# Unread bf16 products in TensorE's gaps, in an eight-layer sequence kernel

### What does this kernel compute?

```python
x = x + _L0_attn_ref(_layernorm(x), ...)   # two-way state-space scan, 256 channels, 16 states
x = x + _L0_ffn_ref(_layernorm(x), ...)    # 16 experts + shared, grouped top-2 gate
x = x + _L1_attn_ref(_layernorm(x), ...)   # 16 heads of 64, relative bias
x = x + _L1_ffn_ref(_layernorm(x), ...)    # dense layer + top-2 of 8 LoRA experts
x = x + _L2_attn_ref(_layernorm(x), ...)   # 16 heads of 8, rotary, causal
x = x + _L2_ffn_ref(_layernorm(x), ...)    # rotary attention, norm, top-2 of 8 experts (GELU), norm
x = x + _L3_attn_ref(_layernorm(x), ...)   # memory layer: F = retention*F + coef*outer(v, k); y = (W_LTM + F) q
x = x + _L3_ffn_ref(_layernorm(x), ...)    # top-2 of 8 experts, SiLU gate, LoRA folded into the weights

def _layernorm(x, axis=-1, eps=1e-05):
    m = jnp.mean(x, axis=axis, keepdims=True)
    v = jnp.var(x, axis=axis, keepdims=True)
    return (x - m) / jnp.sqrt(v + eps)
```

### What does the change do?

A helper issues n bf16 products with the bf16 identity as the stationary operand and its first column repeated 512 times as the moving one, into a PSUM bank; nothing reads what they write. They are put at the start of the stage-closing blocks, before and behind the transposes of the norms, between the last experts' up and gate products of tile 2, before the memory layer's turns, one by one (32 of them) behind each attention's qkv products, before the turns of the maxima's parts, and in the LoRA layer behind the dense products. For the maxima's turns the wait for `split` now comes after the bank is taken instead of before. No operation of the other engines is changed.

```diff
@@ -162,6 +162,7 @@
 
         @block.tensor
         def _(pe):
+            idle_products(PS[3], 4)
             for s in sems[1::5]:
                 pe.sem_clear(s)
 
@@ -187,6 +188,11 @@
 
     def bc(ap, shape):
         return ap.to_broadcast(shape)
+
+    def idle_products(bank, n):
+
+        for _ in range(n):
+            nc.tensor.matmul(bank, ident_b, bc(ident_b[:, 0:1], [P, SEQ]), start=True, stop=True)
 
     def norm_tiles(st, tag, src, dst, dst_t, rms=False, gain_t=None, gain=None, shift=None, extra=None,
                    transposed=True, beside=lambda sp: None):
@@ -248,10 +254,12 @@
             if transposed:
                 @block.tensor
                 def _(pe):
+                    idle_products(PS[5], 8)
                     for j in range(NJ):
                         pe.wait_ge(normed, j + 1)
                         bank = PS[7] if j * P < HALF else PS[6]
                         nc.tensor.transpose(bank[:, j * P:(j + 1) * P], dst[:, j, :], ident).then_inc(turned, 1)
+                    idle_products(PS[5], 3)
 
                 @block.scalar
                 def _(act):
@@ -383,7 +391,7 @@
             due[i] = next(streams[i], None)
 
     def norm_parts(st, tag, src, dst, small, at, dst_t=None, banks=None, rms=False, sq=None, gain_t=None, gain=None,
-                   shift=None, after=None):
+                   shift=None, after=None, spare=None, idle=0):
 
         s_stats, s_mv, s_rstd = small
         ch, normed, turned = st.sem(f"{tag}_chain"), st.sem(f"{tag}_normed"), st.sem(f"{tag}_turned")
@@ -440,6 +448,9 @@
         def tensor(pe):
             if dst_t is None:
                 return
+            if idle:
+                yield at - 1.0
+                idle_products(spare, idle)
             yield at + 3.6
             for j in range(NJ):
                 pe.wait_ge(normed, j + 1)
@@ -867,6 +878,8 @@
                 last = nc.tensor.matmul(place("up", i), up_part(i), XT[:, :], start=True, stop=True)
                 if both:
                     last.then_inc(hid, 1)
+                    if i == 2:
+                        idle_products(DOWN[1], 16)
                     last = nc.tensor.matmul(place("gate", i), w_gate[:, i * P:(i + 1) * P], XT[:, :], start=True, stop=True)
                 last.then_inc(hid, 1)
                 if i >= 1:
@@ -984,6 +997,7 @@
                     yield at + 8.0 + 1.5 * k
                     if k == 0:
                         pe.wait_ge(cp, NJ)
+                        idle_products(PS[7], 20)
                     if i == 1:
                         pe.wait_ge(kn, 1)
                     else:
@@ -1136,7 +1150,8 @@
         SMALL = (stats, mv, rstd)
         Y = st.sb("Y", [P, NJ, D])
         freed = st.sem("x_taken")
-        ln1 = norm_parts(st, "ln1", XN, Y, SMALL, 0.0, dst_t=XT, banks=(PS[5], PS[4]), gain=W("g1"), shift=W("be1_2"))
+        ln1 = norm_parts(st, "ln1", XN, Y, SMALL, 0.0, dst_t=XT, banks=(PS[5], PS[4]), gain=W("g1"), shift=W("be1_2"),
+                         spare=PS[7], idle=10)
         comb2, comb2_t = st.sb("comb2", [P, NJ, E2]), st.sb("comb2_t", [E2, SEQ])
         comb3, comb3_t = comb2, comb2_t
         shared = ExitStack()
@@ -1146,11 +1161,12 @@
             moe2 = experts_parts(box, "x2", gate2, ln1.ready, None, None, W("b1_2"), None, None, W("b2_2", E2), E2,
                                  FF // P, comb2, comb2_t, Y, 7.4, 2.0, stream=w2)
         ln2 = norm_parts(st, "ln2", Y, XN, SMALL, 73.0, gain=W("g2"), shift=W("be2_2"))
-        ln3 = norm_parts(st, "ln3", XO, XN, SMALL, 79.0, dst_t=XT, banks=(PS[5], PS[4]), after=(freed, 1))
+        ln3 = norm_parts(st, "ln3", XO, XN, SMALL, 79.0, dst_t=XT, banks=(PS[5], PS[4]), after=(freed, 1), spare=PS[4], idle=24)
         shared = ExitStack()
         with shared:
             memo = memory_parts(Box(st, shared), ln3.ready, XO, Y, 84.0)
-        ln4 = norm_parts(st, "ln4", XO, XN, SMALL, 132.0, dst_t=XT, banks=(PS[5], PS[4]), after=(memo.added, 1))
+        ln4 = norm_parts(st, "ln4", XO, XN, SMALL, 132.0, dst_t=XT, banks=(PS[5], PS[4]), after=(memo.added, 1),
+                         spare=PS[7], idle=10)
         shared = ExitStack()
         with shared:
             box = Box(st, shared)
@@ -1188,7 +1204,7 @@
         pieces.tensor, pieces.scalar, pieces.gpsimd, pieces.vector = tensor, scalar, gpsimd, vector
         return pieces
 
-    def rope_parts(st, tag, ready, w_qkv, bias, half, tiles4, banks, at, again):
+    def rope_parts(st, tag, ready, w_qkv, bias, half, tiles4, banks, spare, at, again):
 
         vals, parts, qkv, rot, tmp = tiles4
         pj, qcp, vcp, ch, split_off, whole, blank = (
@@ -1219,6 +1235,9 @@
             pe.wait_ge(ready, 2)
             for j in range(NJ):
                 nc.tensor.matmul(banks[j][:, 0:3 * D], XT[:, j * P:(j + 1) * P], w_qkv, start=True, stop=True).then_inc(pj, 1)
+            for i in range(32):
+                yield at + 2.0 + 0.46 * i
+                idle_products(spare, 1)
 
         def scalar(act):
             for j in range(NJ):
@@ -1383,8 +1402,10 @@
                         turn(s)
                 if s % PER == 2 and 1 <= s // PER <= NGR:
                     g = s // PER - 1
+                    to = take("Q", g)
+                    idle_products(to, 4)
+                    to = to.bitcast(BF16)
                     pe.wait_ge(split, g + 1)
-                    to = take("Q", g).bitcast(BF16)
                     view = parts_q[:, :, :].rearrange("p (j r) s -> p j (r s)", j=NJ)
                     for pair in range(2):
                         for j in range(NJ):
@@ -1571,8 +1592,9 @@
         for tag, w_qkv, bias, half, causal, w_o, add_to, bias_o in (
                 ("a2", W("qkv2"), None, False, True, W("o2"), X, None),
                 ("a3", W("qkv3"), W("bqkv3"), True, False, W("o3"), XN, W("bo3"))):
-            ln = norm_parts(st, f"{tag}_ln", X, XN, SMALL, at, dst_t=XT, banks=(RING[1], RING[0]), after=before)
-            rope = rope_parts(st, tag, ln.ready, w_qkv, bias, half, raw, RING, at + 6.0, bool(layers))
+            ln = norm_parts(st, f"{tag}_ln", X, XN, SMALL, at, dst_t=XT, banks=(RING[1], RING[0]), after=before,
+                            spare=WEIGH, idle=10)
+            rope = rope_parts(st, tag, ln.ready, w_qkv, bias, half, raw, RING, WEIGH, at + 6.0, bool(layers))
             head = head8_parts(st, tag, rope, heads, causal, O, RING, WEIGH, at + 26.0, u)
             back = back_parts(st, f"{tag}_pb", head, O, ot[:, 0, :], w_o, add_to, RING, head.end + 0.5, bias=bias_o)
             layers += [ln, rope, head, back]
@@ -2124,6 +2146,7 @@
                     for j in range(NJ):
                         nc.tensor.matmul(PS[2][:, j * P:(j + 1) * P], XT[:, j * P:(j + 1) * P], W("W_T"),
                                          start=(j == 0), stop=False, skip_group_check=True)
+                    idle_products(PS[3], 12)
                     pe.wait_ge(gated, 1)
                     for j in range(NJ):
                         last = nc.tensor.transpose(PS[1][:, j * P:(j + 1) * P], gh[:, j, :], ident)
```

### Where does the old version spend its time?

How to read it: one execution, slowest core, us unless ns; L and a number is a source line. 1 busy time by engine, 2 the same in 40 slices (tenths; PEclk the granted TensorE clock), 3 DMA queues, 4 the chain that set the end, 5 groups by cost and what they waited for, 6 DMA issues and landing times. The chain is left out here.

```text
span 5827.0 us, 66154 instructions
## 1 busy us (share of the span) xinstructions
PE 4465.4 (77%) x20260; PEld 2125.4 (36%) x20260; DVE 3741.8 (64%) x8628; ACT 2689.7 (46%) x5056; POOL 1428.7 (25%) x1580
## 2 busy tenths in 40 slices
PE   4687786977779777697777878688786877869777
PEld 2143243432434224442244422344233442344334
DVE  5667846678466784558755687555865568556554
ACT  2255443654436453264442654435543454426442
POOL 3613510145110440106401063010630116201100
PEclk8888887988879888898888987789887988989678
DMA  4311210123101220013200132001320013201000
GB/s 138 123 45 60 97 55 4 51 66 96 44 4 51 80 94 32 3 51 101 80 26 16 48 102 74 21 22 48 102 74 14 34 47 102 75 2 51 1 26 6
DMA packets 150403, 315.44 MB, mean 54 GB/s; under 512 B 16192, under 2 KB 24896, under 8 KB 150000
## 3 DMA queue, kind: packets, MB, share of 16 engines
q1 hardware_dynamic: 150016, 310.82, 16.8%
HBM read 307.55 MB, written 3.21 MB: 53 GB/s over the span
## 5 line engine op out<-in xcount | busy, mean ns | idle before, releaser
L743 POOL TENSOR_TENSOR heads_work<-heads_work,heads_c_all 128x512 f32<-128x512 f32 x384 | 493.1, 1286 | 586.0 <-DVE heads_work L777 584.3
L1458 ACT ACTIVATE heads_prob<-BANKS 128x512 f32<-128x512 f32 (+3 forms) x768 | 380.5, 517 | 282.6 <-PE BANKS L1355 278.9
L710 PE MATMUL BANKS<-heads_work,WF 128*128 128x512 f32 x768 | 481.8, 715 | 37.3 <-POOL heads_work L743 33.4
L205 POOL TENSOR_TENSOR rstd<-rstd,WF 128x4 f32<-128x4 f32 x24 | 24.2, 1006 | 1668.4 <-DVE rstd L223 1668.4
L1355 PE MATMUL BANKS<-heads_parts_kT,heads_parts_qT 64*128 64x512 bf16 (+3 forms) x768 | 237.5, 364 | 82.1 <-DVE heads_nmax L1485 45.6
L2097 DVE CUSTOM_DVE_ANT_0 attn_biased<-BANKS,attn_toep 128x512 f32<-128x512 f32 x384 | 262.6, 685 | 42.6 <-PE BANKS L1995 38.2
L1485 DVE TENSOR_REDUCE heads_nmax<-BANKS 128x1 f32<-128x512 f32 x384 | 248.5, 681 | 57.4 <-PE BANKS L1355 57.2
L2076 ACT COPY attn_probt<-BANKS 128x512 f32<-128x512 f32 x384 | 223.8, 583 | 126.2 <-PE BANKS L2002 123.8
L2068 ACT ACTIVATE attn_prob<-attn_biased,attn_nmax 128x512 f32<-128x512 f32 x384 | 280.2, 730 | 1.1 <-DVE attn_nmax L2097 0.9
L1482 DVE CUSTOM_DVE_ANT_0 BANKS<-BANKS,WF 128x384 f32<-128x384 f32 (+3 forms) x512 | 243.3, 504 | 45.5 <-PE BANKS L1355 42.4
L768 DVE TENSOR_TENSOR BANKS<-BANKS,m_du 128x512 f32<-128x512 f32 x256 | 179.0, 699 | 140.7 <-PE BANKS L702 128.2
(11 more groups left out here) (917 smaller groups left out, 10703.0 us busy)
## 6 DMA issues: line engine op xcount, KB each, us to landing
heads_c_all<-bc_rows SPq DMA_DIRECT2D x384, 256.0 KB, 3.2
heads_b_all<-bc_rows SPq DMA_DIRECT2D x192, 256.0 KB, 3.6
attn_toep<-bias_line SPq DMA_DIRECT2D x96, 448.0 KB, 4.4
last_x_w<-in_w SPq DMA_DIRECT2D x48, 512.0 KB, 3.4
s_c_all<-bc_rows SPq DMA_DIRECT2D x64, 256.0 KB, 3.4
yheads_c_all<-bc_rows SPq DMA_DIRECT2D x64, 256.0 KB, 3.3
s_b_all<-bc_rows SPq DMA_DIRECT2D x32, 256.0 KB, 3.7
yheads_b_all<-bc_rows SPq DMA_DIRECT2D x32, 256.0 KB, 3.6
```

The costliest lines, as they stand in the source:

```text
L710: nc.tensor.matmul(SUM, ident, work[:, m % RW, :], start=(n == 0), stop=(n == NS - 1)).then_inc(acc, 1)
L743: nc.gpsimd.tensor_tensor(work[:, m % RW, :], work[:, m % RW, :], c_all[:, m % RC, :], ALU.mult).then_inc(rd, 1)
L1458: nc.scalar.activation(prob[:, i % PR, lo:hi], bank("T", i)[:, lo:hi], ACT.Exp).then_inc(exped, 1)
```

### How long did it take before?

| what | value |
|---|---|
| median of 3 runs | 5826.28 us |
| profiled execution | 5828.95 us, span 5827.0 us |
| TensorE (PE) busy | 4465.4 us, 77%, 20260 products |
| VectorE (DVE) busy | 3741.8 us, 64% |
| ScalarE (ACT) busy | 2689.7 us, 46% |
| GpSimd (POOL) busy | 1428.7 us, 25% |
| mean granted TensorE clock | 0.849 of full speed |

### What was expected?

The prediction took TensorE at its lower clock or VectorE's norm and gate chains to set the pace where the change acts. Eight passes at 12 us give 96 us, so 5730 us, 8 times in 10 between 5650 and 5805.

### Faster or slower?

Change in run time: -0.33%.

The changed kernel takes 5811.01 us (median of 8 runs, 5800.84 to 5813.95) against 5829.09 us for the kernel before in the same comparison: ratio 0.9967, 95% interval 0.9956 to 0.9978. That is 18 us, or 0.3%, less.

A forecast was written before the change was run, and what follows sets the result against it.

The forecast's parts named there:

- The clock would come back earlier behind the gaps: TensorE behind idle gaps, where the granted clock is 0.50: the products should bring an earlier return to 2.4 GHz for f32 work.
- About 60 us per pass at the low clock would halve and give back 30 us of TensorE's time: Stretches with TensorE full at 0.50, such as in the second attention: about 60 us per pass, halved at full clock.
- The products would fit the waits: About 250 products per pass at 0.36 us, up to 90 us, nearly all in waits; eight to ten per norm gap.
- Of 30 us regained per pass, 12 would lie on the path: Per pass, 12 of TensorE's 30 us regained shorten the chain, since VectorE holds much of the rest.
- one general discount for VectorE: Over the whole pass: only 12 of 30 us taken as gain, since VectorE holds much of the rest.
- wait for the top-2 chain whatever the clock: Last experts' second gate product: held by VectorE's top-2 chain at either clock; no separate size given.
- the way to a slower kernel: Products still queued when data arrive delay the chain: 22 us against 12 regained, about 5,910 us; chance of slower 0.09.
- some warmth is lost again: Part of the regained clock is lost again; no place or size given.
- VectorE holds the rotary part and the attentions: Rotary part: VectorE busy 1.43 of 1.50 with TensorE idle, so VectorE holds much of the regained time; no separate size.
- the forecast's 96 us: Whole kernel: total gain from eight passes at 12 us each, giving about 5,730 us.

### Why was the prediction wrong?

The prediction counted on a faster kernel, 5730 us with a range of 5650 to 5805 us; it came out at 5811.01 us against 5829.09 us, ratio 0.9967. The direction was right and the size five times too large. Point by point:

- **The clock would come back earlier behind the gaps.** Right. The mean granted clock rose from 0.849 to 0.909, and TensorE's real work at 1.2 GHz fell from 120 to 68 us per pass, worked out from the two traces.
- **About 60 us per pass at the low clock would halve and give back 30 us of TensorE's time.** Mis-sized. The fall is 52 us, and TensorE's real work became 20 us per pass shorter (551 to 531 us). In the memory layer, where products were meant to help too, the work at 1.2 GHz hardly changed (32.6 to 32.4 us) and neither did the layer (90.0 to 89.8 us).
- **The products would fit the waits.** They were sized at 0.36 us each, but follow each other in 0.23 us at the full clock. For the three larger norms they fit: the transposes' wait for VectorE fell from 165.0 to 17.1 us and did not turn into lateness. Ahead of the second experts a gap of 8.7 us got ten of them, with a few more at the end of the block before, and they ended 2.99 us before the data in every pass. In two of six passes the clock fell in that gap; there two up products took 3.76 us, as before the change, and the layer 63.5 us, against 61.0 us in the other four and 62.9 us before. No kernel with this gap filled was run.
- **Of 30 us regained per pass, 12 would lie on the path.** This step failed, and most of all by a term that was missing: a pass became only 3.6 us shorter. The forecast counted the gains, took one general discount for VectorE, and put what the products take back, as lateness or as warmth lost later, at nothing. Two such losses, of about 2 and 3 us per pass, were there. With both taken out the real work was 18 us per pass shorter and the pass about 7 us; the share of 12 in 30 was thus near the mark, which may be luck.
- **First loss, the main one with the second: products in front of ready work.** The last experts' second gate product was said to wait for the top-2 chain whatever the clock. With the norm heated that chain starts sooner, and the product's operand was there at 1674.45 us; the 16 unread products held TensorE until 1676.80 us. With those 16 alone taken out the kernel took 5794.23 us, 17 us less, and the layer 60.9 us instead of 62.7 us. The danger itself, TensorE working in order, stood in the prediction, as the way to a slower kernel, but not in the sum.
- **Second loss: warmth spent early is missing late.** In the first experts TensorE runs ahead, idles 2.70 us instead of 0.50 us for VectorE's gate weights, and falls to 1.2 GHz for the first of the steps that close the layer: 1.91 us instead of 1.05 us for eight products, and 43.2 us instead of 40.3 us for the layer. With that norm's 11 products alone taken out the kernel took 5795.37 us, 16 us less, and the layer 40.2 us; with the gap filled by 12 more the layer took 41.1 us and the kernel 5801.84 us. The prediction said that some warmth is lost again, but gave it no price.
- **VectorE holds the rotary part and the attentions.** Right. Without any unread product in the heads stage the two small attentions took 279.1 us per pass, with them 277.1 us, for 10.2 us less of TensorE's time. VectorE was busy 106 and 120 us in them either way. Yet these products pay: without them the kernel took 5834.37 us, more than the changed kernel's 5811.01 us, though its ten runs spread from 5821.43 to 5867.46 us.

The main cause of the small gain is therefore that the unread products took back much of what they gave, in two places: with both taken out the kernel took 5778.93 us against 5825.76 us for the kernel before in the same comparison, ratio 0.9920, interval 0.9901 to 0.9939. That is a gain of 47 us, of which the changed kernel had 18 us. About half of the forecast's 96 us is still missing then. An estimate for most of it: TensorE's work became 20 us per pass shorter and not 30 us, which at the forecast's share of 12 in 30 is 8 us per pass, or 64 us. Part may also be the second experts' early fall of the clock, up to 2.5 us in each pass that has it; this is read from the traces only.

### What carries over to other kernels?

Put heating products only where the trace shows a wait that outlasts them, size them by what they take at the full clock so that they do not end early, and work out that wait anew for the heated kernel, since the work ahead of it has moved. When a stretch is made faster ahead of a fixed wait, look at the work behind the wait: the gap gets longer and the clock may fall there, so that a cold but unbroken run can beat a warm one with a hole. Compare layer by layer; a gain of 0.3% was here made of 7.1 us gained in four layers and 2.9 us lost in one, per pass, and a mean clock of 0.909 said nothing of it.

### What did the runs show of the hardware?

The four scaling operations of the first small attention's norm take either 3.55 or 4.85 us in the same kernel, from pass to pass, when they meet GpSimd's fills. The two timelines, before and changed:

```profile
1926.09 3.55 DVE L424 TENSOR_SCALAR XN<-X,mv,rstd 128x128 f32<-128x128 f32 x4 [1.12 <-POOL rstd L396]
```

```profile
1926.64 4.85 DVE L432 TENSOR_SCALAR XN<-X,mv,rstd 128x128 f32<-128x128 f32 x4 [1.12 <-POOL rstd L404]
```

In the kernel before the long form came in the first of the six loop passes and the short one in the other five, in the changed one the long form in all six, and in the other kernels both; elsewhere, with GpSimd idle, four such operations take 1.12 us. That is 1.1 us per pass in the means of the table, more than the 0.5 us by which the first small attention got longer; the kernel with a bare heads stage had the long form in four of its six passes, so no product of that stage is needed for it. What sets the form was not tried. The Trainium skill's page "SBUF — State Buffer", section "SBUF: two separate sides", has it that a VectorE operation in a two-port mode and a GpSimd operation lock a shared pair of ports, each for its whole instruction, and that the other one blocks meanwhile. The trace agrees so far that two of the scalings stand for 2.31 and 2.12 us in the short form and for 3.33 and 3.13 us in the long one; it does not show who holds the ports, and as the longest of the fills takes 1.32 us, one fill alone does not account for such a stay.

The unread products, 512 columns of bf16, follow each other in 0.23 us at the full clock (12 in 2.77 us). A gap of 1.04 us in the last experts left the clock at 1.00, and one of 2.70 us in the first experts was followed by 0.50. The same gap of 2.99 us ahead of the second experts' transposes had either outcome: in two of six passes the clock fell inside it, in the other four some 2.3 us behind its end, and the layer took 63.5 or 61.0 us. So the length of a gap alone did not tell when the clock fell.
